# Last layer's end: the last unit's gate and up products ahead of the pending down products, its last tokens by tiles of 128

## The edit

TensorE: unit 7's first part runs without `down` products in it; `down(5, 0)` stands behind the second pair of products of the second part, and `down(5, 1)` to `down(5, 3)` behind all of unit 7's products. For unit 7, `down` waits per tile of 128 tokens in the second part. VectorE: `hidden` for the second part stands ahead of each `h_lo` of unit 6; the two residual additions of units 4 and 5 stand around the first `select` of unit 7; the second part's comparisons stand ahead of the first part's `h_lo`; the second part's `select` and `h_lo` are each cut into two operations of 128 tokens. ScalarE: the second part's `h_hi` is cut likewise, and one wait for the `down` products of unit 5 is added ahead of unit 7's first `h_hi`.

```diff
--- before.py
+++ after.py
@@ -806,7 +806,7 @@
                 mm.then_inc(g_gu, 1)
 
             def down(u, t):
-                pe.wait_ge(g_hl_s, 2 * u + t // 2 + 1)
+                pe.wait_ge(g_hl_s, 2 * u + (t // 2 + 1 if u < UNITS - 1 else max(t, 1)))
                 if u % 2 == 0 and u and t % 2 == 0:
                     pe.wait_ge(g_res, u - 2 + t // 2 + 1)
                 seq = [(e, a, w) for e in range(4) for a, w in passes()]
@@ -835,8 +835,10 @@
             for part in range(2):
                 for e in range(4):
                     gate_up(UNITS - 1, e, part)
-                    if e % 2:
-                        down(UNITS - 3, 2 * part + e // 2)
+                    if part and e == 1:
+                        down(UNITS - 3, 0)
+            for t in range(1, QUAD):
+                down(UNITS - 3, t)
             for u in (UNITS - 2, UNITS - 1):
                 for t in range(QUAD):
                     down(u, t)
@@ -1372,8 +1374,12 @@
                 if part == 0:
                     h_hi(final - 1, 0)
                     h_hi(final - 1, 1)
+            act.wait_ge(g_dn, 2 * ((UNITS - 3) // 2 + 1))
             h_hi(UNITS - 1, 0)
-            h_hi(UNITS - 1, 1)
+            for t in range(2, QUAD):
+                act.wait_ge(g_sp, 2 * final + t)
+                nc.scalar.activation(g_hh[:, final % 2, :, t * P:(t + 1) * P], g_h[:, final % 2, :, t * P:(t + 1) * P],
+                                     ACT.Copy).then_inc(g_hh_s, 1)
 
         def mamba_weights():
 
@@ -2074,9 +2080,9 @@
 
                     def select():
                         settle()
-                        half = BANK // 2
-                        for at in range(lo, hi, half):
-                            toks = slice(at, at + half)
+                        width = P if lo else BANK // 2
+                        for at in range(lo, hi, width):
+                            toks = slice(at, at + width)
                             h = g_h[:, u % 2, :, toks]
                             nc.vector.tensor_tensor(h, keep[:, :, toks], h, ALU.mult).then_inc(g_sp, 1)
 
@@ -2138,20 +2144,24 @@
             hidden(final, 0, 1)
             hidden(final, 1, 1)
             h_lo(final - 1, 0)
+            hidden(final, 2, 1)
             h_lo(final - 1, 1)
-            residual(UNITS // 2 - 2, 0)
-            hidden(final, 2, 1)
+            hidden(final, 3, 1)
             (compare, masks, select), (compare_last, masks_last, select_last) = selection(final)
             compare()
-            hidden(final, 3, 1)
             masks()
+            residual(UNITS // 2 - 2, 0)
+            select()
             residual(UNITS // 2 - 2, 1)
-            select()
+            compare_last()
             h_lo(final, 0)
-            compare_last()
             masks_last()
             select_last()
-            h_lo(final, 1)
+            for t in range(2, QUAD):
+                toks = slice(t * P, (t + 1) * P)
+                dve.wait_ge(g_hh_s, 2 * final + t)
+                nc.vector.tensor_tensor(g_hl[:, final % 2, :, toks], g_h[:, final % 2, :, toks],
+                                        g_hh[:, final % 2, :, toks].bitcast(F32), ALU.subtract).then_inc(g_hl_s, 1)
             for i in range(2):
                 residual(UNITS // 2 - 1, i)
```

## The computation

```python
def _L1_ffn_ref(x, w_gate, w_up, w_down):          # w_gate, w_up: 256 x 1024, w_down: 1024 x 256
    def _sparsify_2to4(h):
        g = h.reshape(B, S, I // 4, 4)
        _, idx = jax.lax.top_k(jnp.abs(g), 2)       # the two largest of each four are kept
        ...
    h = jax.nn.silu(x @ w_gate) * (x @ w_up)
    return _sparsify_2to4(h) @ w_down

x = x + attention(layernorm(x))
x = x + ternary_ffn(layernorm(x))
x = x + mamba(layernorm(x))
x = x + _L1_ffn_ref(layernorm(x), ...)
return x
```

## Baseline

| what | value |
|---|---|
| median of three runs (lowest to highest) | 1728.73 us (1726.64 to 1728.74) |
| the profiled execution's own time | 1728.79 us |
| its span (first to last instruction) | 1727.0 us |
| busy over the span: TensorE, VectorE, ScalarE, GpSimd | 96%, 81%, 73%, 44% |
| mean granted TensorE clock over the span | 0.985 |
| VectorE busy, 1701.30 to 1711.50 us / 1711.50 to 1715.00 us | 9.04 of 10.20 us / 3.43 of 3.50 us |
| TensorE busy, 1715.00 to 1719.00 us | 0.14 of 4.00 us |
| granted TensorE clock, 1711.50 to 1715.00 / 1719.00 to 1721.00 / 1721.00 to 1723.80 us | 1.00 / 0.57 / 0.70 |

### Profiler output for the unedited kernel

The page is one execution under the profiler, slowest core; times in us unless marked ns, Lnnn a source line. Parts: engine busy times, 40 slices in busy tenths (PEclk is TensorE's granted clock), DMA queues, the critical chain, the costliest instruction groups (busy, mean ns, idle before and its releaser), DMA issues.

```text
span 1727.0 us, 31389 instructions
## 1 busy us (share of the span) xinstructions
PE 1649.3 (96%) x9564; PEld 1366.6 (79%) x9564; DVE 1394.7 (81%) x2319; ACT 1267.8 (73%) x2380; POOL 765.0 (44%) x717
## 2 busy tenths in 40 slices
PE   8999999999999999999997899789999899999998
PEld 7899889998999889989996788556557656557887
DVE  7788878887787778777876667878888788888997
ACT  5777777777777777777774555799996899984442
POOL 4444445443545354445442111059883079881000
PEclk9999999999999999999999999989999999999999
DMA  3000000000000000000000000023220022240000
GB/s 99 32 20 19 28 27 18 18 30 24 16 16 28 24 15 15 27 24 15 22 0 16 35 0 0 4 87 108 94 89 13 18 108 97 98 142 5 13 13 25
DMA packets 25105, 64.13 MB, mean 37 GB/s; under 512 B 2832, under 2 KB 8976, under 8 KB 24784
## 3 DMA queue, kind: packets, MB, share of 16 engines
q1 hardware_dynamic: 25040, 63.31, 10.8%
HBM read 60.94 MB, written 2.36 MB: 37 GB/s over the span
## 4 chain that ended last, share of the span: by engine, by line
PE 63%; POOL 18%; DVE 10%; issue 6%; ACT 2%; DMA 1%; POOLq 0%; DVEq 0%; SPq 0%; ACTq 0%
POOL m_h L2494 16%; PE ps L567 11%; PE ps L529 10%; PE ps L552 7%; PE ps L484 7%; PE ps L580 5%; PE ps L507 5%; PE ps L802 4%; PE ps L709 3%; PE ps L814 2%; PE ps L730 2%; POOL prob L2364 1%; PE ps L984 1%; POOL prob L2357 1%; DVE m_delta L2175 1%
## 5 line engine op out<-in xcount | busy, mean ns | idle before, releaser
L2494 POOL TENSOR_TENSOR m_h<-m_h,m_C 128x1024 f32<-128x1024 f32 x128 | 309.6, 2424 | 161.4 <-DVE m_h L2238 161.0
L2238 DVE TENSOR_TENSOR_SCAN m_h<-m_y,ps 128x1024 f32<-128x1024 f32 x128 | 291.0, 2283 | 44.9 <-PE ps L939 41.8
L2364 POOL TENSOR_SCALAR prob<-prob,rinv 128x128 f32<-128x128 f32 (+7 forms) x256 | 229.2, 903 | 212.7 <-DVE rinv L1655 206.2
L2357 POOL TENSOR_SCALAR prob<-prob 128x128 f32<-128x128 f32 (+7 forms) x256 | 188.4, 736 | 285.5 <-ACT prob L1077 277.0
L946 PE MATMUL ps<-m_h,ident 128*128 128x512 f32 x512 | 246.0, 603 | 11.2 <-POOL m_h L2494 11.1
L1621 DVE TENSOR_TENSOR pt_lo<-ps,pt_hi 128x512 fp32r<-128x512 f32 (+2 forms) x320 | 189.4, 604 | 81.0 <-ACT pt_hi L1090 79.2
L1614 DVE CUSTOM_DVE_ANT_0 prob<-prob,bias 128x128 f32<-128x128 f32 (+7 forms) x256 | 213.9, 853 | 7.9 <-POOL prob L2357 4.7
L1077 ACT ACTIVATE prob<-ps 128x128 f32<-128x128 f32 (+7 forms) x256 | 165.9, 653 | 67.2 <-PE ps L529 66.6
L1090 ACT ACTIVATE pt_hi<-ps 128x512 fp32r<-128x512 f32 (+2 forms) x320 | 162.9, 531 | 66.5 <-PE ps L552 64.5
L1464 ACT ACTIVATE m_u<-m_uT,m_bT 128x256 f32<-128x256 f32 x512 | 210.7, 497 | 0.1
L1083 ACT ACTIVATE prob<-prob,nmax 128x128 f32<-128x128 f32 (+7 forms) x256 | 198.2, 776 | 3.0 <-DVE nmax L1614 2.0
(11 more groups left out here) (263 smaller groups left out, 3960.2 us busy)
## 6 DMA issues: line engine op xcount, KB each, us to landing
m_C<-bc_dram SPq DMA_DIRECT2D x64, 512.0 KB, 3.6
wqk_raw<-wqk_in SPq DMA_DIRECT2D x16, 512.0 KB, 3.2
wv_raw<-wv_in SPq DMA_DIRECT2D x16, 256.0 KB, 2.6
wo_raw<-wo_in SPq DMA_DIRECT2D x16, 256.0 KB, 2.8
q_raw<-wgu_in SPq DMA_DIRECT2D x8, 256.0 KB, 2.7
raw<-wgu_in SPq DMA_DIRECT2D x1, 2048.0 KB, 8.1
out<-x SPq DMA_DIRECT2D x8, 256.0 KB, 2.1
x<-x_in SPq DMA_DIRECT2D x2, 512.0 KB, 4.4
```

Source lines behind the costliest of these rows:

```text
L2238: nc.vector.tensor_tensor_scan(m_h[:, 2 * (v % 2) + e, :], m_da[:, 2 * (v % 2) + e, :], drive(e), 0.0, ALU.mult, ALU.add).then_inc(scan_do ...
L2357: nc.gpsimd.tensor_scalar(prob[:, at:at + n], prob[:, at:at + n], CLIP, -CLIP, ALU.min, ALU.max).then_inc(s_clipped, 1)
L2364: nc.gpsimd.tensor_scalar(prob[:, at:at + n], prob[:, at:at + n], rinv[:, k:k + 1], 1.0, ALU.mult, ALU.mult).then_inc(norm_done, 1)
L2494: nc.gpsimd.tensor_tensor(state, state, m_C[:, v, :], ALU.mult).then_inc(hc_done, 1)
```

## On the chip

About level: a run takes 0.17% less time than it did.

The changed kernel took 1724.44 us (median of 13 runs, 1722.83 to 1727.66), the kernel before, run beside it, 1727.82 us (13 runs). The ratio is 0.9983 with a 95% interval of [0.9975, 0.999]: 0.17% faster, 2.9 us of 1728, the interval 1.7 to 4.3 us. (The ratio is not the quotient of the two medians, which lie 3.4 us apart.) The profiled execution took 1724.25 us, with a span of 1722.5 us.

The account below looks back on a forecast made before the run. The prediction took VectorE to set the end in the last 25 us, with no work removed. Its terms, -0.6 - 6.6 + 2.9 + 0.6 = -3.7 us, gave 1725.1 us, range 1723.4 to 1727.4.

Parts of the forecast that it names:

- VectorE sets the end, and 6.6 us of waiting and slow matmuls can go: Last 25 us: nine down groups left at 1704.19 end at 1723.7 instead of 1717.1, 6.6 us of waiting and slow matmuls.
- The last gate and up product ends 0.6 us earlier: Unit 7's second part: third product can start about 1700.7, the last ends near 1703.6, 0.6 us earlier.
- Two more groups stand behind, plus 2.9 us: TensorE behind unit 7's last product: 11 down groups stand there instead of 9, plus 2.9 us.
- A new wait for a residual, 0.6 us: Unit 6's first down group needs a residual that now ends near 1708.4, costing 0.6 us.
- The sum: Whole kernel: -0.6 - 6.6 + 2.9 + 0.6 = -3.7 us, likeliest time 1725.1 us.
- The likelier side: Whole kernel: faster by over 0.2% (3.5 us), chance 0.52, against within 0.2% 0.44 and slower 0.04.
- TensorE reaches the last low parts without idling or slowing: Tail: VectorE's last low part comes near 1717.5, its tile before near 1716.9; TensorE reaches them about 1717 without idling.
- The way to the other side: Unit 7's first part: 1.8 us TensorE idle slows next matmuls, everything behind 2 us later, whole gain lost, end 1730 us.

## Looking back

### Why the prediction came true, and which of its terms were off

The main cause of the gain: VectorE has the last low parts ready earlier (29.88 us after the last unit's first gate and up product, 1716.21 - 1686.33, against 31.13 in the kernel before), so the last 24 matmuls start earlier, and they run at the full clock. The tail, from that first product to the start of the last residual addition, fell from 35.85 to 32.88 us, by 2.97 us. In the kernel before, TensorE stood idle for 3.94 us until VectorE had the last low parts, and the 24 matmuls behind that idle took 4.64 us. In the changed kernel they start 1.39 us earlier, counted from the last unit's first product (29.80 against 31.19 us), without any idle ahead of them, and take 3.05 us, 1.59 us less. The second piece is a price of the idle: with the idle of the kernel before merely filled with useless matmuls, the last 24 started at the same 31.19 us and took 3.14 us. VectorE's shorter chain buys both pieces. With the VectorE and ScalarE parts alone the tail was 32.97 us; with TensorE's new order alone it was 38.72 us, and the kernel 0.17% slower (ratio 1.0017).

The prediction, 1725.1 us, was 0.7 us above the measured median of 1724.44, though the gain that it forecast, 3.7 us, was larger than the 2.9 us of the measured ratio. It counted from 1728.8 us; run again beside the change, the kernel before took 1727.82 us, 1.0 us less. So the time came out under the forecast although the gain came out smaller, and the time alone does not tell how good the sum was. Its points, where a down group means the 12 matmuls that multiply 128 tokens by the down weights:

- **VectorE sets the end, and 6.6 us of waiting and slow matmuls can go.** Right, but for 0.2 us. The tail of the kernel before holds 6.4 us of it: 35.83 us to the end of the last matmul, less 16.30 us to the first of the nine down groups and 13.1 us for these at full rate (9 x 1.44 us, and 0.16 us until the last matmul has ended). All of it went.
- **The last gate and up product ends 0.6 us earlier.** Measured 0.48 us: the first down group behind it starts 15.82 us after the last unit's first product (1702.15 - 1686.33) against 16.30.
- **Two more groups stand behind, plus 2.9 us.** Right: 2 x 1.44 us.
- **A new wait for a residual, 0.6 us.** This is the term of the sum that was mis-sized. From the last matmul before it to full stride behind it, it cost 1.03 us (32.85 us to the end of the last matmul, less 15.82, less 11 x 1.44 and 0.16), of which 0.80 us is the idle that the timeline shows. VectorE waited 0.75 us for the product whose multiplication had been moved ahead of a low part, a wait that the prediction does not name, and the residual ended at 1707.27, or 1708.83 in the time of the kernel before (1.56 us later, as the last unit's first product is there), where 1708.4 was forecast.
- **The sum.** With the measured terms it is -0.48 - 6.4 + 2.88 + 1.03 = -3.0 us, where -3.7 was forecast. The four terms split the measured time, so they add up by construction. The likelier side, faster by over 0.2%, got a chance of 0.52; the measured 0.17% lies on the other side, within 0.2%, and the interval holds both.
- **TensorE reaches the last low parts without idling or slowing.** It did, at 1717.69 in the time of the kernel before (1716.13 + 1.56) where about 1717 was forecast, but the prediction did not ask whether that was needed. With the down products left between the gate and up products, and the VectorE and ScalarE parts in, TensorE idled 0.52 us ahead of the last groups and 2.68 us in all after the last product, and the tail was the same but for 0.09 us. The 0.48 us gained on the last product and the idle avoided (0.80 us against 2.68) are paid back by the two groups that moved behind. Nor did every idle slow the matmuls: behind 2.00 us (two lines of VectorE exchanged) and 2.44 us (tiles of 128 alone) the last 24 took 3.15 us.
- **The way to the other side: 1.8 us of idle in the first part slows the products behind it.** It did not happen. The idle was 1.64 us, and the 24 matmuls behind it took 3.15 us in the chain of waits.

The edits of the change don't add. The exchange of two lines that puts VectorE's comparisons for the last 256 tokens ahead of a low part gave 2.84 us alone, the tiles of 128 gave 2.98 us alone, and all of it together 2.97 us. The 1.5 us of slow matmuls can be won back only once. What the second shortening of VectorE's chain would add was probably lost where the change made VectorE wait for a product multiplied ahead of a low part: 1.23 us with TensorE's old order, 0.75 us with the new one. That the rest of the new order costs time is shown: the change without its tiles, which has the exchange in it, had a tail of 33.98 us, the exchange alone 33.01. That the early multiplication is the reason was not tested by itself. With the new order TensorE's own chain, a residual addition and then 96 matmuls in a row, ends no earlier either.

The Trainium skill, "Perfetto Trace Analysis", section "Optimization Strategies", says it so: "When the matmul engine is idle waiting for other engines to finish their work, optimize those engines that are blocking the critical path to keep the matmul engine going." These runs agree: two lines exchanged on VectorE took the tail from 35.85 to 33.01 us, an order of TensorE alone that moves its pending work behind took it to 38.72 us.

Open: an order with both shortenings and without the early multiplication, which made VectorE wait, was not tried. The 0.09 us between the whole change and its VectorE and ScalarE parts is one execution of each and no finding. Each price of an idle, too, comes from one profiled execution; whether the same kernel pays the same price in its other executions is not shown.

### What to carry to other kernels

Ask first which engine releases the last wait, and shorten its chain. Moving the waiting engine's pending work into its idle gained nothing here, and made the end 2.87 us later where the releasing engine needed that work. Price an idle of TensorE together with the matmuls behind it: behind 3.94 us of idle they cost 1.5 us more, which useless matmuls in the idle won back; behind 2.44 us they cost nothing more. Try each edit of a bundle alone: here two of them brought the whole gain, each by itself, and the other edits of the order, measured without the tiles, cost about 1 us.

### What the runs showed of the hardware

One and the same idle had two prices. The kernel before and the one with TensorE's order alone both idled 3.94 us ahead of the same 24 matmuls, which took 4.64 and 5.34 us. The windows show that the clock fell at different moments (the stretch; its length; busy time and instructions of PE, PEld, DVE, ACT, POOL; granted clock; DMA share; GB/s). The kernel before:

```profile
1718.00:1719.00 1.00, 0.00 (x0) 0.00 (x0) 1.00 (x2) 0.00 (x0) 0.00 (x0) 1.00 0.00 0
1719.00:1720.00 1.00, 0.92 (x5) 0.92 (x6) 0.63 (x2) 0.00 (x0) 0.00 (x0) 0.65 0.00 0
1720.00:1721.00 1.00, 1.00 (x6) 1.00 (x6) 0.00 (x0) 0.00 (x0) 0.00 (x0) 0.50 0.43 148
```

TensorE's order alone:

```profile
1717.00:1718.00 1.00, 0.00 (x0) 0.00 (x0) 0.29 (x1) 0.68 (x1) 0.00 (x0) 0.57 0.00 0
1718.00:1719.00 1.00, 0.01 (x1) 0.02 (x1) 1.00 (x2) 0.00 (x0) 0.00 (x0) 0.50 0.00 0
...
1722.00:1723.00 1.00, 1.00 (x7) 1.00 (x7) 0.00 (x0) 0.00 (x0) 0.00 (x0) 0.50 0.00 0
```

The tiles of 128 alone, where TensorE idled 2.44 us up to 1719.00:

```profile
1718.00:1719.00 1.00, 0.00 (x0) 0.00 (x0) 0.91 (x3) 0.83 (x2) 0.00 (x0) 1.00 0.00 0
1719.00:1720.00 1.00, 1.00 (x8) 1.00 (x9) 1.00 (x2) 0.00 (x0) 0.00 (x0) 1.00 0.00 0
```

In the first the clock fell from 2.4 to 1.2 GHz only when the matmuls had begun: they start at 1719.08, and a mean of 0.65 up to 1720.00 puts the fall at about 1719.3 if it fell once. In the second it fell during the idle, and it was still low when the matmuls had run for three microseconds. Behind 2.44 us of idle it did not fall. The Trainium skill, "TensorE: Matmul & The Clock Gate", section "What's actually happening", tells of two such states, 1.2 and 2.4 GHz, chosen by how busy the engine has been of late. The windows agree on the two levels: they show 0.50 and 1.00, and 0.65 and 0.57 where the clock fell. At the low level a matmul of 256 columns started every 0.21 us (in the kernel with TensorE's order alone), at the high one every 0.12 us (12 in 1.44 us), a factor of 1.8 where the clock's is 2.
